# Cross-attention and mixture-of-experts block: score stacks over all 128 rows, every score bias a matmul

**Profile.** The page is one execution under the profiler, slowest core; times in us unless marked ns, Lnnn a source line. Parts: engine busy times, 40 slices in busy tenths (PEclk is TensorE's granted clock), DMA queues, the critical chain, the costliest instruction groups (busy, mean ns, idle before and its releaser), DMA issues.

```text
span 949.2 us, 24695 instructions
## 1 busy us (share of the span) xinstructions
PE 880.0 (93%) x9090; PEld 723.4 (76%) x9091; DVE 546.6 (58%) x1223; ACT 478.0 (50%) x892; POOL 412.7 (43%) x425
## 2 busy tenths in 40 slices
PE   4768899999999999899789999999999999999994
PEld 3446657777777777667678888889999999999973
DVE  4636775676766676665668666564444444444431
ACT  4657787878787887766323332423332233233221
POOL 3135554555555554455205777203333333333332
PEclk9857778999999999998989999999999999999998
DMA  7875645444444332102304767643334443333332
GB/s 235 182 198 158 158 114 113 125 125 121 116 115 125 91 74 59 30 13 70 111 1 152 251 234 255 196 165 63 63 66 67 67 65 57 62 63 65 52 52 23
DMA packets 101063, 103.20 MB, mean 109 GB/s; under 512 B 9168, under 2 KB 91696, under 8 KB 100976
## 3 DMA queue, kind: packets, MB, share of 16 engines
q1 hardware_dynamic: 79808, 66.82, 26.8%
q0 software_dynamic: 16096, 28.75, 14.5%
q10 hardware_dynamic: 5072, 6.43, 2.3%
HBM read 56.26 MB, written 45.52 MB: 107 GB/s over the span
## 4 chain that ended last, share of the span: by engine, by line
PE 84%; DMA 6%; DVE 3%; issue 2%; ACT 2%; SPq 1%; POOL 0%; ACTq 0%; POOLq 0%
PE bank L1446 9%; PE bank L1447 9%; PE bank L1448 9%; PE bank L1487 4%; PE bank L1489 4%; PE bank L1490 4%; PE bank L1118 4%; PE bank L1066 4%; PE bank L1143 4%; PE bank L1245 3%; PE bank L1185 3%; PE bank L1247 2%; PE bank L1246 2%; PE bank L1100 2%; PE bank L1159 2%
## 5 line engine op out<-in xcount | busy, mean ns | idle before, releaser
L1446 PE MATMUL bank<-arena 128*128 128x256 f16 x800 | 218.7, 273 | 5.4 <-DVE arena L1886 5.4
L1447 PE MATMUL bank<-arena 128*128 128x256 f16 x800 | 218.7, 273 | 0.0
L1448 PE MATMUL bank<-arena 128*128 128x256 f16 x800 | 218.7, 273 | 0.0
L745 POOL DMA_INDIRECT out<-arena x71 | 110.2, 1553 | 231.1 <-ACT arena L1021 215.5
L627 POOL TENSOR_TENSOR arena<-arena 128x512 f16<-128x512 f32 x128 | 136.6, 1067 | 134.2 <-ACT arena L834 133.6
L1904 DVE TENSOR_TENSOR arena<-arena,bank 128x512 f32<-128x512 f32 x107 | 73.5, 687 | 164.5 <-PE bank L1448 143.7
L1033 ACT ACTIVATE arena<-bank 128x512 f32<-128x512 f32 x107 | 63.9, 598 | 197.7 <-PE bank L1448 188.7
L1623 DVE TENSOR_REDUCE arena<-bank 128x4 f32<-128x512 f32 x128 | 88.1, 689 | 111.1 <-PE bank L1118 110.8
L1487 PE MATMUL bank<-arena 128*128 (+1 forms) x400 | 109.0, 273 | 0.0
L1489 PE MATMUL bank<-arena 128*128 (+1 forms) x400 | 109.0, 273 | 0.0
L1490 PE MATMUL bank<-arena 128*128 (+1 forms) x400 | 109.0, 273 | 0.0
(11 more groups left out here) (209 smaller groups left out, 2024.9 us busy)
## 6 DMA issues: line engine op xcount, KB each, us to landing
stage<-wall SPq DMA_DIRECT2D x22, 512.0 KB, 4.3
xslots<-pad_row POOLq DMA_DIRECT2D x10, 1040.0 KB, 6.9
arena<-xslots SPq DMA_DIRECT2D x32, 260.0 KB, 3.2
arena<-xrows SPq DMA_DIRECT2D x25, 256.0 KB, 4.2
arena<-k_scr SPq DMA_DIRECT2D x48, 128.0 KB, 4.0
arena<-q_scr SPq DMA_DIRECT2D x48, 128.0 KB, 5.3
arena<-ctxT SPq DMA_DIRECT2D x16, 256.0 KB, 3.5
k_scr<-arena SPq DMA_DIRECT2D x16, 256.0 KB, 2.6
```

The lines of the kernel that those rows point to most:

```text
L745: G.indirect_dma_start(out, bass.IndirectOffsetOnAxis(ap=tile_id[:, t, w:w + 1], axis=0), ysb[p][:, w, :], None, compute_op=ALU.add).then_ ...
L1446: mm(o, hi, xh[1 + p][:, c, :], start=(c == 0), stop=False)
L1447: mm(o, hi, xl[1 + p][:, c, :], start=False, stop=False)
L1448: last = mm(o, lo, xh[1 + p][:, c, :], start=False, stop=(c == C - 1))
```

**Old kernel.**

| what | before |
|---|---|
| median time | 952.66 us |
| time of the profiled execution | 950.94 us |
| its span in the profile | 949.2 us |
| TensorE matmul busy | 880.0 us (93%), 9090 instructions |
| TensorE weight load busy | 723.4 us (76%) |
| VectorE / ScalarE / GpSimd busy | 546.6 / 478.0 / 412.7 us |
| share of the chain that ended last, by engine | PE 84%, DMA 6%, DVE 3%, issue 2%, ACT 2% |
| mean granted TensorE clock | 0.95 |

**Reference program.**

```python
q = _shape(query @ q_w.T + q_b)          # query = layernorm(x)
k = _shape(key @ k_w.T + k_b)            # key = ctx
attn = jnp.einsum('bhqd,bhkd->bhqk', q, k) * scale + bias   # bias: (1, 16, 128, 128)
attn = jnp.where(mask, -jnp.inf, attn)
probs = jax.nn.softmax(attn, axis=-1)
...
x = x + jnp.tanh(g_xattn[0]) * attention(x, ctx)
x = x + jnp.tanh(g_ffn[0]) * (shared_experts(x) + routed_experts(x))
```

**Patch.**

`ROW_MAX` moves from row 49 to row 127, so that `scores` reads 127 rows of both stacks (49 before) and `scores_t` reads 128 (50 before). Rows 49 to 126 hold zeros: each stack is cleared once, buffers 0 and 1 by VectorE and buffer 2 by GpSimd. The constant rows are written after the clearing, by DMAs that are now issued in `stack_keys` of the first three pairs. All 128 units of `scores` take their bias from a matmul of the unit matrix; the 61 ScalarE copies and their semaphore are gone. In the prologue of VectorE, the statistics of x tiles 8 to 12 move from before the low parts of the first pairs to after them, and two clearings stand there.

```diff
-ROW_MASK, ROW_MAX = 48, 49
+ROW_MASK, ROW_MAX = 48, P - 1
...
+            def const_rows_of(b):
+                if b < 2:
+                    sp.wait_ge(cleared, 2 * b + 2)
+                else:
+                    sp.wait_ge(cleared_last, 2)
+                for t, at, k, ready in ((KS, ROW_MAX, 1, ks_in), (QS, ROW_MASK, 0, qs_in)):
+                    sp.dma_start(t[b][at:at + 1], const_row[0:1, k, :].unsqueeze(1).to_broadcast([1, NH, 2 * S]))\
+                        .then_inc(ready[b], 16)
+
             def stack_keys(n):
...
                 sp.wait_ge(k_out, 16 * n + 16)
+                if n < 3:
+                    const_rows_of(b)
...
             load_stage(0, attw[0])
-            sp.wait_ge(const_rows, 2)
-            for t, at, k in [(t, ROW_MASK, 0) for t in QS] + [(t, ROW_MAX, 1) for t in KS]:
-                sp.dma_start(t[at:at + 1], const_row[0:1, k, :].unsqueeze(1).to_broadcast([1, NH, 2 * S]))\
-                    .then_inc(rows_const, 16)
             load_stage(1, attw[1])
...
             pool.wait_ge(setup_dve, 4)
+            for t in (KS[2], QS[2]):
+                G.memset(flat(t).bitcast(F32), 0.0).then_inc(cleared_last, 1)
             route_constants()
...
-            def set_score_bias(i, n):
-                act.wait_ge(mx_ready, 8 * i + n)
-                A.activation(psS[:, :], bq_f[:, bass.ts(n % NQ, 512)], ACT.Copy).then_inc(score_bias_set, 1)
...
-            set_score_bias(0, 7)
...
-                if i + 1 < NPAIR:
-                    set_score_bias(i + 1, 1)
...
                 if n == 0:
-                    pe.wait_ge(qs_in[i % 3], 48 * (i // 3 + 1))
-                    pe.wait_ge(ks_in[i % 3], 64 * (i // 3 + 1))
+                    pe.wait_ge(qs_in[i % 3], 48 * (i // 3 + 1) + 16)
+                    pe.wait_ge(ks_in[i % 3], 64 * (i // 3 + 1) + 16)
...
-                if copied_bias(8 * i + n):
-                    pe.wait_ge(score_bias_set, (8 * i + n - 7) // 2 + 1)
-                else:
-                    mm(bank[:, :], ident16[:, :], bq_f[:, bass.ts(k, 512)], start=True, stop=False, skip_group_check=True)
+                mm(bank[:, :], ident16[:, :], bq_f[:, bass.ts(k, 512)], start=True, stop=False, skip_group_check=True)
                 for h in range(QUAD):
-                    last = mm(bank[:, bass.ts(h, S)], QS[i % 3][0:ROW_MASK + 1, QUAD * k + h, bass.ts(b, S)],
-                              KS[i % 3][0:ROW_MASK + 1, QUAD * k + h, bass.ts(b, S)], start=False, stop=True,
+                    last = mm(bank[:, bass.ts(h, S)], QS[i % 3][0:ROW_MAX, QUAD * k + h, bass.ts(b, S)],
+                              KS[i % 3][0:ROW_MAX, QUAD * k + h, bass.ts(b, S)], start=False, stop=True,
                               skip_group_check=True)
...
+            def clear_stack(t):
+                V.memset(flat(t).bitcast(F32), 0.0).then_inc(cleared, 1)
...
             scale2 = float(HD)
+            clear_stack(KS[0])
+            clear_stack(QS[0])
             x_stats(0, 4)
...
             ln_scales(2, 4, 4)
-            x_stats(8, 5)
+            clear_stack(KS[1])
             v_low(0)
             xn_low(1)
+            clear_stack(QS[1])
             k_low(1)
-            x_stats(13, 3)
+            x_stats(8, 8)
```

More of the change, by code:

```diff
@@ L180, in build @@
         mrow16 = carve([S], F16, 2)
-        const_row = prob_lo[3].rearrange("p a b -> p (a b)").rearrange("p (a b) -> p a b", a=2)
+        const_row = hlo[0].rearrange("p (a b) -> p a b", a=2)
         pb = [es.enter_context(nc.psum_tensor(f"bank{i}", [P, 512], F32)) for i in range(8)]
@@ L201, in build @@
         const_rows = sem("const_rows")
-        rows_const = sem("rows_const")
+        cleared = sem("cleared")
+        cleared_last = sem("cleared_last")
         idents = sem("idents")
@@ L241, in build @@
         ks_in = [sem(f"ks_in{n}") for n in range(3)]
-        score_bias_set = sem("score_bias_set")
         s_mm = sem("s_mm")
@@ L373, in bank_s @@
             return psC if n < 7 and n % 2 else psS
-        def copied_bias(n):
-            return n >= 7 and n % 2
         def fill_units(i):
@@ L501, in _ @@
             sp.wait_ge(mask_out, 16)
-            sp.wait_ge(rows_const, 16 * 6)
+            sp.wait_ge(const_rows, 2)
             stack_keys(0)
@@ L951, in _ @@
                     out_high(i - 1, psT)
-                if i + 1 < NPAIR:
-                    set_score_bias(i + 1, 3)
                 if j < NPAIR:
@@ L963, in _ @@
                     max_row(i + 1, 0)
-                    set_score_bias(i + 1, 5)
                 if j + 1 < NPAIR:
@@ L972, in _ @@
                 exponential(i, 7)
-                if i + 1 < NPAIR:
-                    set_score_bias(i + 1, 7)
                 if i < 3:
```

**After the run.** The edit saved 3.2% of the run time.

The changed kernel takes 921.24 us (median of 4 runs, 920.54 to 921.47) against 951.79 us for the kernel before in the same comparison: a ratio of 0.9676, 95% interval 0.966 to 0.9693. It is 30.5 us faster.

The account below looks back on a forecast made before the run. The prediction took TensorE to bound the attention. From 952.7 us it added 14 us for bias matmuls and took off 6 us for waits, 3 us for the prologue and 10 us for the clock: about 948 us, between 931 and 962 us.

Parts of the forecast that it names:

- the wider score matmuls: Scores in the attention: wider matmuls stream the same 128 columns and should cost nothing themselves; no term in the sum.
- 61 bias matmuls cost at least 14 us: Attention: 61 added matmuls of 512 columns hold TensorE 0.23 us each at full clock, 0.43 at half; at least 14 us.
- Waits for the ScalarE copy, 6 us off: Between 80 and 420 us: the waits of scores for the ScalarE copy go away, 6.4 us.
- Prologue 3 us shorter: Prologue: moving the statistics behind the low parts ends VectorE's wait for x, freeing about 3 us net of the clearings.
- 10 us from the clock: From 60 to 160 us: taller stacks, denser bias matmuls and fewer stalls bring full clock earlier; 10 us taken of 23.
- 49-row scores by themselves keep the clock low: From 60 to 160 us: clock stays at half while TensorE is busy with 49-row scores, about 53 of 100 us.

**Why the prediction was wrong.**

The forecast was 948 us, between 931 and 962 us; the kernel took 921.24 us, 30.5 us below its predecessor where some 4 us were expected. The direction was right, but the term that made the kernel faster was put at nothing.

**The main cause, which the forecast declared to be nothing.** It said that the wider score matmuls stream the same 128 columns and should cost nothing themselves, and so gave the width no term in the sum. The change of width was the gain. At full clock each unit of four score matmuls with 49 or 50 rows, between matmuls of 128 rows, held TensorE for 0.33 us and delayed the next matmul by another 0.10 us; with over 64 rows it held it for 0.22 us and delayed nothing. The changed kernel, brought back to 49 and 50 rows and to nothing else, took 960.1 us, 1.4% more than the kernel before in that comparison (945.44 us); with 96 and 97 rows it took 919.22 us in a single run. Between these two, in pairs 4 to 11, which run at full clock, TensorE's busy time falls from 210.81 to 186.64 us with the same matmuls: 24.2 us for 256 switches of row height, 0.09 to 0.10 us each. Over the whole execution it falls by 52 us, from 887.4 to 835.6 us, part of which can be the clock's. The profiled spans differ by 37.0 us (954.4 and 917.4), 7.4 us of that ahead of the first `project_out`; the other 15 of the 52 us went into waits, most of them for VectorE.

It was to be read beforehand. The chain of the kernel before had a bias matmul of 512 columns at 0.23 us and, right behind it, four matmuls of 128 columns at 0.33 us; and the load queue sat idle for "issue", that is with nothing in the profile to wait for, for 51 us ahead of the two lines with 49 and 50 rows, against 4.5 us ahead of the next line, that of the values. The Trainium skill, page "TensorE: Matmul & The Clock Gate", section "LDWEIGHTS (loading the stationary operand)", says that a load's time goes by columns and not by rows; the traces agree for a single load (99 ns with 49 rows, 99 with 127). What differed was not the load but whether it ran under the matmul ahead of it. The same page of the Trainium skill, in "The mechanism" under Part 3, says that a load is pulled ahead of running matmuls when its row group doesn't conflict or when it goes to the background weight buffer, and lists as seen in traces that loads overlap with running matmuls only where their row groups differ. The list doesn't hold here: the loads of 127 rows behind a bias matmul of 128 rows started 0.03 us behind its own load and ran under it, while those of 49 rows came 0.33 us behind. The measurement decides. Why the boundary lies between 64 and 65 rows, and what the load waits for there, no run shows.

**61 bias matmuls cost at least 14 us, as every instruction added to TensorE after 160 us is paid in full: right with narrow rows, not in the changed kernel.** With narrow rows and all biases by matmul, pairs 4 to 11 took 26.35 us each in place of 25.51 us. That is 0.21 us for a matmul, 13 us for 61. With wide rows TensorE is no longer busy throughout: with the ScalarE copies put back in place of the 61 matmuls, it was busy for 5.8 us less in pairs 4 to 11, and they took only 0.9 us less; the whole kernel took 922.5 us against 920.32 us for the changed one beside it.

**Waits for the ScalarE copy, 6 us off: about right.** They were 8.7 us in the attention before and none after. But with the copies put back beside wide rows, the waits of 13.8 us cancel what the matmuls saved. So cost and benefit of the bias part nearly balance, once TensorE isn't the only bound. With narrow rows they don't: there the rest of the change (bias matmuls, clearing, order of the prologue) made the kernel some 13 to 15 us slower (960.1 against 945.44 us).

**Prologue 3 us shorter: not seen.** VectorE no longer waits for x until 24 us, yet the first transposed scores start at 48.51 us in place of 45.66 us, and at pair 0's `project_out` the changed kernel is 1.0 us behind. The chain now runs there through SyncE's queue and the transfers of the stacks. But the traces of kernels with this same prologue have the first transposed scores anywhere from 42.5 to 48.5 us, so a term of 3 us can't be judged from one trace of each.

**10 us from the clock: the clock rose, what it gave can't be told apart.** From pair 0 to pair 3 the granted clock rose from 0.76 to 0.95, so the time at 1.2 GHz fell from about 36 us (0.48 x 75.87) to 6 us. That stretch became 11.5 us shorter; the 84 switches in it account for up to 8.7 us, less at least 2.5 us for twelve bias matmuls. The same changed kernel, profiled again, took 67.60 us there at a clock of 0.92. The clock in this stretch was 0.90 with narrow rows and all biases by matmul, 0.92 with wide rows and the copies, 0.90 with 96 rows, so no part of the change stands out as what raises it; and these runs come from another comparison, where the kernel before, of which no trace was kept there, was also granted more over the whole execution (0.947 to 0.960 in seven runs, against 0.950). Nor do 49-row scores by themselves keep the clock low, as the forecast had it: from 100 to 110 us the kernel before ran them at a clock of 1.00. From pair 11 to pair 14 the clock rose too, from 0.93 to 1.00, and that stretch became 9.0 us shorter. What the clock gave is left open. From pair 3 to 11, at full clock on both sides, 13.9 us of the gain cannot be its.

**Given back.** Pairs 4 to 11 had 256 switches before the change. At 0.10 us each, 26 us were to be had, less 7 us for the bias matmuls; 13.9 us came. TensorE now waits for VectorE, above all `project_out` for the low part of the queries (L1596), 0.5 us once a pair, and scores wait for the maxima of VectorE, 6.6 us in all, most of it in pairs 1 to 3. After pair 14, where the code is the same, the changed kernel takes 511.78 us against 508.17 us. The difference is in the first shared experts (from 479.10 to 626.09 us before, 147.0 us; from 445.16 to 596.19 us after, 151.0 us). All three traces with the ScalarE copies took 507.3 to 508.2 us behind pair 14, all five with bias matmuls only 510.6 to 512.6 us. The cause isn't known: the chain holds three loads of `xrows` before and four after, but a second trace of the changed kernel has two of them and still took 510.68 us.

**What to carry to other kernels.**

Compare in the chain what a matmul costs by its columns with what the same columns cost in a neighbour of another shape; and look at the weight-load queue for idle time that nothing released. Where matmuls of few rows (49 to 64 here) are mixed unit by unit with matmuls of 128 that share TensorE's order, filling the operands with zero rows to 65 or more can pay: here 0.10 us at each change of height, for four memsets of 1.76 us on VectorE, at times when it had waited for x before, and two on GpSimd (3.5 us together). It pays in full only while TensorE is the bound: of 26 us that the switches cost in eight pairs, and 7 us that the added bias matmuls took, 13.9 us of gain came. The effect goes by the number of changes, and where a unit of 49 rows stood right behind one of 50 it cost nothing (0.43 us at 1.2 GHz in place of 0.54 us), so sorting the short matmuls together would be another way; that wasn't tried.

**What the runs showed of the hardware.**

- Going from a matmul of 128 rows to one of 49, 50 or 64 rows, or back, cost TensorE about 0.10 us (0.103 and 0.086 us a switch over 128 switches each, at full clock); with 65, 96, 97 or 127 rows beside 128 it cost nothing. It was the same at 1.2 GHz: four matmuls of 50 rows behind one of 128 took 0.54 us, four of 128 rows 0.43 us.
- The cost lies at the change, not in the short matmuls: four matmuls of 49 rows right behind four of 50 took 0.43 us at 1.2 GHz, the same as four of 127 rows.
- Values behind the transposed scores show it on the way out, with a first matmul of 0.12 us against 0.01 us.
- Mean time of one matmul in the profile, 223 to 230 ns for the score groups in all kernels, hides all of this: it is the latency of one, and the loss lies between their starts.
